# Packing the keys of two heads into one strip of 32 rows, with zeros in the queries, in the self-attention of a decoder layer

**Trace summary.** One profiled execution on the slowest core, in us unless ns is written; L12 is line 12 of the kernel. 1 busy time (PEld: TensorE's weight loads), 2 busy tenths in 40 slices (PEclk: granted clock), 3 DMA queues, 4 the chain that ended last, 5 costly groups with the idle time before them and its releaser, 6 DMA issues. The chain is left out here.

```text
span 562.9 us, 16507 instructions
## 1 busy us (share of the span) xinstructions
PE 522.0 (93%) x5456; PEld 400.0 (71%) x5456; DVE 386.6 (69%) x1465; ACT 310.3 (55%) x1012; POOL 323.5 (57%) x390
## 2 busy tenths in 40 slices
PE   3889999999999999999999999999999999999950
PEld 1657687778887778878887777888776557666530
DVE  2046868897787979788797979778687542444283
ACT  1333857576584858567484857568466323322233
POOL 2566357776676858567676857666024531444344
PEclk9699999999999999999999999999999999999985
DMA  9805621111111111011101101010411037876573
GB/s 250 243 19 151 176 81 44 60 44 59 42 53 53 34 30 42 17 42 26 38 23 28 42 9 42 20 49 16 134 28 60 11 110 214 188 180 121 136 225 115
DMA packets 61603, 45.83 MB, mean 81 GB/s; under 512 B 16631, under 2 KB 60163, under 8 KB 61569
## 3 DMA queue, kind: packets, MB, share of 16 engines
q1 hardware_dynamic: 54608, 40.20, 24.9%
q0 software_dynamic: 5376, 4.36, 4.3%
q10 hardware_dynamic: 1584, 0.84, 0.6%
HBM read 29.08 MB, written 19.83 MB: 87 GB/s over the span
## 5 line engine op out<-in xcount | busy, mean ns | idle before, releaser
L1338 ACT ACTIVATE prob_b<-score_b,negmax_b 128x128 f32<-128x128 f32 x256 | 99.3, 397 | 80.8 <-DVE negmax_b L1780 80.8
L2202 POOL DMA_INDIRECT slots_dram<-row,slot_no x64 | 64.6, 1010 | 71.3 <-DVE slot_no L1855 47.8
L2142 POOL TENSOR_TENSOR qk_rs<-qk_ms,minus_half 128x16 f32<-128x16 f32 x32 | 95.1, 2973 | 2.7
L1780 DVE CUSTOM_DVE_ANT_0 score_b<-bank,mask_b 128x128 f32<-128x128 f32 x256 | 56.4, 286 | 31.2 <-PE bank L763 27.2
L792 PE MATMUL bank<-wvo,att_bT 128*128 128x256 f32 x256 | 59.7, 385 | 0.0
L792 PEld LDWEIGHTS bank<-wvo,att_bT 128*128 128x128 f32 x256 | 47.3, 190 | 7.9 <-issue 0.5
L2180 POOL TENSOR_SCALAR_AFFINE_SELECT prob_a<-prob_a 128x512 f32<-128x512 f32 x64 | 45.8, 748 | 12.3 <-ACT prob_a L1300 12.1
L2222 POOL DMA_INDIRECT y_dram<-e_out,ex x16 | 24.8, 1553 | 45.1 <-DVE e_out L1887 30.5
L1338 ACT ACTIVATION_READ_ACCUMULATOR prob_b<-score_b,negmax_b 128x1 f32 x256 | 50.0, 196 | 0.0
L1790 DVE TENSOR_TENSOR prob_b<-prob_b,rec_b 128x512 f32<-128x512 f32 x64 | 46.8, 732 | 2.2
L1345 ACT ACTIVATE prob_bT<-bank 128x512 f32<-128x512 f32 x64 | 37.0, 604 | 6.0 <-PE bank L635 4.4
(11 more groups left out here) (172 smaller groups left out, 1208.8 us busy)
## 6 DMA issues: line engine op xcount, KB each, us to landing
ew<-in_ew SPq DMA_DIRECT2D x12, 352.0 KB
slots_dram<-ex SPq DMA_DIRECT2D x16, 136.5 KB
ex<-slots_dram SPq DMA_DIRECT2D x16, 136.5 KB, 2.9
ewd<-in_ewd SPq DMA_DIRECT2D x12, 176.0 KB
xT<-in_xT SPq DMA_DIRECT2D x16, 128.0 KB, 2.1
ctxT<-in_ctxT SPq DMA_DIRECT2D x16, 128.0 KB, 2.1
x_in<-in_x SPq DMA_DIRECT2D x16, 128.0 KB
x2T_all<-x2T SPq DMA_DIRECT2D x16, 128.0 KB, 2.3
```

What stands on the lines that cost most here:

```text
L1338: ins = eng.activation(prob_b[:, h, :], score_b[:, h, :], ACT.Exp, bias=negmax_b[:, h:h + 1], scale=-1.0, accum_out=den_b[:, h:h + 1])
L1780: ins = eng.tensor_tensor_reduce(score_b[:, h, :], bk_sb[g][:, P * j:P * j + P], mask_b[:, :], -SCALE_B, 3.0e38, ALU.add, ALU.min, negmax_ ...
L2142: eng.tensor_tensor(out, eps_tile, minus_half[:, 0:n], ALU.pow).then_inc(done_s, 1)
L2202: eng.indirect_dma_start(out=slots_dram[:, :], out_offset=bass.IndirectOffsetOnAxis(ap=slot_no[:, k:k + 1], axis=0), in_=row[:, :], in_off ...
```

**Old kernel.**

| | us |
|---|---|
| median of 3 runs | 567.98 (566.46 to 567.99) |
| profiled execution, its own time | 564.61 |
| its span | 562.9 |
| PE busy in the span | 522.0 (93%) |
| DVE busy | 386.6 (69%) |
| ACT busy | 310.3 (55%) |
| POOL busy | 323.5 (57%) |

**Reference program.**

```python
H = 16; D = 16                                  # heads, channels of a head
qkv = jnp.einsum('btc,oc->bto', x, W_qkv).reshape(B, T, 3, H, D)
q, k, v = (jnp.transpose(qkv[:, :, n], (0, 2, 1, 3)) for n in range(3))
q = q * cos + _rotate_half(q) * sin
k = k * cos + _rotate_half(k) * sin
q = _rms_norm(q)                                # over the 16 channels of a head
k = _rms_norm(k)
scores = jnp.einsum('bhqd,bhkd->bhqk', q, k) * scale
scores = jnp.where(causal[None, None], scores, -1e9)
out = jnp.einsum('bhqk,bhkd->bhqd', softmax(scores), v)
return out_heads_joined @ W_o.T
...
x = _layernorm(x + self_attention(x))
x = _layernorm(x + cross_attention(x, ctx_2048, itok))
x = _layernorm(x + experts(x))
```

**Change tried.** The key channels are put in another order in the projection's weights (on the host), so that the keys of heads 8a+j and 8a+4+j lie side by side. The 16 key heads then fill eight fields of 32 of `qk_pad` without zeros, and two turns take them all. The queries keep a field of 32 for each head: heads 0 to 3 of every eight have their 16 channels in its first half and heads 4 to 7 in its second half, with zeros in the other half. A score matmul still has 32 rows, and two heads share the same rows of keys. The copy to `kT` has 256 columns instead of 512, and the scaling by the norm is three VectorE instructions instead of one.

```diff
@@ a_turn (TensorE)
                 for s in range(2):
-                    for g in range(4):
+                    for g in range((4, 2)[s]):
                         heads = qk_pad[:, H * s + 4 * g:H * s + 4 * g + 4, :].rearrange("p h d -> p (h d)")
                         mm = turn(bk_tr[s][:, P * g:P * g + P], heads)
                     mm.then_inc(a_tr, 1)
@@ a_scores (TensorE)
                 for j in range(4):
                     rows = slice(VW * j, VW * j + VW)
-                    mm = eng.matmul(bk_sa[j][:, P * g:P * g + P], kT[rows, g, :], qT[rows, g, :],
+                    mm = eng.matmul(bk_sa[j][:, P * g:P * g + P], kT[rows, g // 2, :], qT[rows, g, :],
                                     start=True, stop=True)
@@ a_k_copy (ScalarE)
-                eng.activation(kT[:, :, :], bk_tr[1][:, :].rearrange("p (g q) -> p g q", q=P),
+                eng.activation(kT[:, 0:2, :], bk_tr[1][:, 0:2 * P].rearrange("p (g q) -> p g q", q=P),
                                ACT.Copy).then_inc(a_kT, 1)
@@ a_scale (VectorE)
-                eng.tensor_tensor(qk_pad[:, :, 0:HD], qk_rot[:, :].rearrange("p (i d) -> p i d", d=HD),
-                                  qk_rs[:, :, None].to_broadcast([P, 2 * H, HD]), ALU.mult).then_inc(a_qk, 1)
+                q_to = qk_pad[:, 0:H, :].rearrange("p (a b j) d -> p a b j d", b=2, j=4)
+                q_of = qk_rot[:, 0:CM].rearrange("p (a b j d) -> p a b j d", b=2, j=4, d=HD)
+                q_rs = qk_rs[:, 0:H].rearrange("p (a b j) -> p a b j", b=2, j=4)
+                for b in range(2):
+                    eng.tensor_tensor(q_to[:, :, b, :, HD * b:HD * b + HD], q_of[:, :, b, :, :],
+                                      q_rs[:, :, b, :, None].to_broadcast([P, 2, 4, HD]), ALU.mult)
+                k_to = qk_pad[:, H:H + H // 2, :].rearrange("p h d -> p (h d)").rearrange("p (i d) -> p i d", d=HD)
+                eng.tensor_tensor(k_to, qk_rot[:, CM:2 * CM].rearrange("p (i d) -> p i d", d=HD),
+                                  qk_rs[:, H:2 * H, None].to_broadcast([P, H, HD]), ALU.mult).then_inc(a_qk, 1)
@@ _layouts (host)
+    key_heads = np.array([4 * (2 * a + b) + j for a in range(2) for j in range(4) for b in range(2)])
+    key_order = np.arange(3 * CM)
+    key_order[CM:2 * CM] = CM + (HD * key_heads[:, None] + np.arange(HD)).reshape(-1)
-        "wqkvT": T(i["L0_attn_W_qkv"].T),
+        "wqkvT": T(i["L0_attn_W_qkv"][key_order].T),
```

**Effect.** The edit hardly moved the run time (-0.26%).

The changed kernel took 565.56 us (median of 22 runs, 564.19 to 567.09) against 566.91 us of the kernel before (22 runs beside them, 564.58 to 569.01). The ratio is 0.9974 with an interval of 0.9963 to 0.9985: 1.5 us faster, between 0.9 and 2.1 (the medians themselves are 1.35 us apart). The forecast gain was 3.5 us.

A forecast was written before the change was run, and what follows sets the result against it. The prediction took TensorE to bound the kernel where the change acts; 567.98 us less 3.5 us for two turns in each of 16 tiles gave 564.5 us, with a range of 562.5 to 567.2.

The forecast's parts named there:

- The copy to `kT`: Copy of 0.58 us loses half its columns; in the loop it ends 0.66 us before the scores, so its gain is hidden.
- The forecast gain: Two of eight turns removed, 0.22 us a tile over 16 tiles: 3.5 us, of which 2.4 us in the loop.
- The mechanism: TensorE's sequence is unbroken in the loop, so removing two of eight turns (0.87 us) saves 0.22 us a tile.
- the count of tiles: All 16 tiles gain 0.22 us: 11 in the loop, the others counted in full despite PE's occasional waits.
- The price on VectorE: Split scaling adds at most 0.3 us, hidden in the loop by 3.6 us spare; first tiles lose a few tenths.
- The strongest counter-case: Longer DVE work delays a result TensorE awaits each turn, 0.3 us in 16 tiles; about 569.5 us; slower given 0.07.
- the part behind the loop: After the loop, PE busy 142.13 of 162.00 us; transfers and experts answer in their own way, 1 us either way.

**Why the prediction was right about the direction and too high in size.**

The mechanism held in the loop. There TensorE bounds the kernel: it is busy for all of a loop turn, before and after. Eight turns took 0.87 us in sequence and six take 0.65 us, and the loop turn fell from 25.06 to 24.85 us. This is the main cause of the measured gain: from the second loop turn to the last, nine loop turns bring 1.94 us in the traces of the kernel before and after, 0.216 us each, and the same stretch brings 1.99 us when the two turns are left out and the copy to `kT` is shortened, with the scaling as before. The second of the eleven loop turns gains as much, and the first gives its share back, so that ten make 2.2 us; the whole kernel became 1.5 us faster (ratio 0.9974, 0.9963 to 0.9985).

The step that failed is the count of tiles. The prediction took 0.22 us for all 16 tiles, 3.5 us in all, and said of the five outside the loop that they count in full, since the shorter copy to `kT` is partly on the path there. Only tile 1 brings 0.22 us, less the 0.14 us by which its scaling ends later; this is seen when the kernel before and the changed one get the same extra matmuls in TensorE's waits of the first 40 us, which makes their clocks alike there. Tiles 0, 2, 3 and 15 bring nothing. In tile 0 the product behind the turns waits for a transfer into `ewd`: the weight load waited 0.47 us for it before and 0.67 us with the change. In tiles 2 and 3 the turns stand between the output product of the self-attention and a turn of `x` that waits for VectorE's norm of that same product. At tile 3 the distance between the two was 5.11 us with eight turns and 5.12 us with six, when only the turns were cut; with the full change it was 5.25 us with six and 5.26 us when the removed turns were put back outside the loop. TensorE waits for what it no longer works. In tile 15 the scores, which do wait for the copy to `kT` (0.94 us before and after), come 0.20 us earlier against the rest, and that is given back at the next turn of `x`, which then waits 0.28 us for VectorE. The profile before showed it for tile 3: the row for the turn of `x` at 87.53 us has an idle time of 0.17 us that ended with VectorE's `x`. For tile 15 it showed no wait, but VectorE's `x` was ready only 0.06 us ahead of the turn (386.74 and 386.80 us).

The price on VectorE was rightly called hidden in the loop, with 3.6 us to spare in a turn (4.2 us, when the whole turn of 25.06 us is taken and not its first 24.50), and a few tenths in the first tiles. But these tenths were not put into the sum, and the first loop turn was missed. The split of the scaling adds 0.14 us in sequence (0.82 against 0.68 us). With only the split made, the loop turn stayed at 25.07 us, while the traces lose 0.14 us at tile 1 and 0.30 us more up to the second loop turn, some 0.4 to 0.5 us in all. In the first loop turn of the changed kernel TensorE waits 0.3 us for the weighted probabilities, which gives back that turn's 0.22 us. With the two turns cut and the scaling left alone, that wait is gone and the first loop turn gains as the others do. The Trainium skill, on its page "VectorE: DVE Perf Modes", in the section on the TRN2 errata, says that VectorE's instructions on SBUF data carry a fixed cost each, whatever their size, and gives (N+151)/0.96 ns for a float32 addition of two tensors, measured there at 512 and 2048 columns. For the multiplications here the trace agrees within 3%: 284, 418 and 683 ns at 128, 256 and 512 columns, where the formula has 291, 424 and 691.

The strongest counter-case, a VectorE result that TensorE waits for in every turn of the loop, did not come. Its time of 569.5 us was also not quite its own sum: 16 times 0.3 us less the 3.5 us of the turns is 1.3 us, which makes 569.3.

The copy to `kT` did what was said: it fell from 0.58 to 0.37 us and shows nowhere in the loop, as scores start when the projection ahead of them ends.

That the forecast time of 564.5 us came within 1.1 us of the measured 565.56 is partly luck. It started from 567.98 us, the median of three runs, where 22 runs of the kernel before have 566.91; this start, 1.07 us too high, hid half of the 2 us by which the gain was overrated.

The sum in place of the forecast: 2.2 us from ten loop turns, 0.2 us from tile 1, nothing from tiles 0, 2, 3 and 15, the gain of the first loop turn given back, and some 0.4 us lost to the split of the scaling at the start (0.14, 0.08 and 0.14 us in tiles 1, 2 and 3), beside what it takes in that first loop turn. That gives about 2.0 us up to the end of the loop. With the extra matmuls, which brought both kernels to the same mean clock of 0.981, the traces are 2.02 us apart behind the loop. The medians differed by 1.9 us (565.52 and 563.62), but their intervals allow 0.6 to 3.3.

What stays open is the difference between these 2.0 us and the 1.5 us measured; the interval of the latter (0.9 to 2.1 us) holds both. There are two candidates. The first is the part behind the loop, for which the prediction allowed 1 us either way. From the turn of `x` of tile 15 to ScalarE's last instruction it took 169.24 us in the trace of the kernel before (386.80 to 556.04), 169.23 with extra matmuls and 168.55 with only the scaling split, and between 169.44 and 169.82 us in the five traces of kernels with six turns in the loop: 0.2 to 0.6 us more. These are single executions, and no run shows why it should be so.

The second is TensorE's clock at the start. In the profiles, the kernel before was at 1.2 GHz from 14 to 24 us, the changed one from 15 to 29 us and from 39 to 42 us, and the offset grew by 2.8 us between the scores of tile 0 and the cross-attention scores of tile 0. The page "TensorE: Matmul & The Clock Gate" of the Trainium skill, under "What's actually happening", describes these two levels, 1.2 and 2.4 GHz, as set by how busy the engine has been; the trace agrees in that the fall at 14 us in the kernel before came behind a wait of 1.91 us. The mean clock was lower over all runs of the changed kernel (0.9718 against 0.9746), but it differed as much between two sets of runs of that same kernel (0.9707 and 0.9738), and in the second set, with 0.9750 of the kernel before beside it, the gain was 1.4 us as well. The second stretch at 1.2 GHz, near 38 to 42 us, came also with all turns kept and only the scaling split. So it isn't shown that the change lowers the clock; it is shown that the clock moves a single execution by more than the change is worth, since one and the same projection took 1.82 us at a granted clock of 1.00 before and 2.80 us, mostly at 0.50, with the change, and stretches of this kind make up most of the 2.8 us.

**What to carry to other kernels.**

Take the worth of removed work from a stretch where the engine's sequence has no wait at all, and count it only for those stretches. In this kernel one wait behind the place of the cut was enough to make two turns worth nothing there, and even a row without a wait was, where the result it needs had ended only 0.06 us before: look at when the other engine finished, and not only at the idle time. Instances of the same code in the prologue, the loop and the epilogue need a reading each. When a gain is a few tenths of a per cent, compare the starts of the same instructions in two traces point by point; that resolved 0.2 us a loop turn, where medians of 12 runs left an interval of 1.5 to 2.5 us.

**What the runs showed of the hardware that was not expected.**

The clock of the first 45 us moves a single execution more than this change does. Two executions of nearly the same program differed by 1.8 us before the loop (+1.50 us for the split scaling alone, +3.28 us for the cut turns alone, both against the kernel before at its 51.69 us). The four matmuls of 512 columns behind the scores of tile 0 took 1.98 us in the first, where the granted clock was 1.00, and 3.78 us in the second, where it was 0.50. Afterwards their loops ran at their own constant pace, 25.07 and 24.84 us a turn. Eight extra groups of matmuls in TensorE's waits raised the mean clock of the kernel before from 0.974 to 0.981 and brought no gain that can be measured (0.9990, 0.9972 to 1.0007).
